# Moving the softmax normalisation flush inside an attention window, and the low-rank tail preparation behind the first output projection

## The edit

Three edits. The weight rows of the first projection and their transposes have two buffers each, not three. The flush of the previous window's normalisation is emitted at step `cc == 5` of window 0 and `cc == 7` of the other windows, not at `cc == 3`. The load of the low-rank columns and the 64 VectorE operations on them stand behind `c1` and the fence of the second projection, just ahead of the weight loads of its first group, which wait for them; the tiles `qtail`, `ktail` and `ltmp` live in that stage alone.

```diff
-    wqrows = [sbA(f"wqrows{i}", [128, D], BF16) for i in range(3)]
-    wqT = [sbA(f"wqT{i}", [128, NCH * 128], BF16) for i in range(3)]
+    wqrows = [sbA(f"wqrows{i}", [128, D], BF16) for i in range(2)]
+    wqT = [sbA(f"wqT{i}", [128, NCH * 128], BF16) for i in range(2)]
...
-        b = i % 3
+        b = i % 2
...
-                    if cc == 3 and pending_norm:
+                    if cc == (5 if w == 0 else 7) and pending_norm:
                         tok_bcast_copy = flush_norm()
                         st.tok_bcast_copy = tok_bcast_copy
...
     P.set_fence()
-    qtail = sb0("qtail", [128, NCH * 128], BF16)
-    ktail = sb0("ktail", [128, NCH * 128], BF16)
-    ltmp = sb0("ltmp", [128, NCH * 8], F32)
-    lows = sbL("lows", [128, NCH * 256], BF16)
-    tok_lows = P.dmas("gpsimd", "low", ...)
-    for h in range(H):
-        ...                       # four VectorE operations a head, to qtail and ktail
-    lows_stack.close()
...
-    P.set_fence()
     outproj_ln("c1", ctx1_d, x_d, w2_slice_1, bo_bf, dest1,
                ctx_ready=ctx1_done, w2_ready=outwT_ready, resid_ready=[],
                c_stack=c1_stack)
...
+    qtail = sb2("qtail", [128, NCH * 128], BF16)
+    ktail = sb2("ktail", [128, NCH * 128], BF16)
+    ltmp = sb2("ltmp", [128, NCH * 8], F32)
+    lows = sbL("lows", [128, NCH * 256], BF16)
     P.set_fence()
+    tok_lows = P.dmas("gpsimd", "low", ...)
+    for h in range(H):
+        ...
+    lows_stack.close()
     emit_group_weights(0)
     emit_group_weights(1)
     emit_x2t_load(0)
     emit_x2t_load(1)
```

More of the change, by code:

```diff
@@ L275, in build_program @@
     ec_order = [16, 17] + list(range(16))
-    tok_wqrow = [None, None, None]
-    tok_wqtp = [None, None, None]
-    tok_wq_used = [None, None, None]
+    tok_wqrow = [None, None]
+    tok_wqtp = [None, None]
+    tok_wq_used = [None, None]
     tok_evac = [None] * 4
@@ L670, in build_program @@
     kv1_stack.close()
-    P.set_fence()
-    qtail = sb0("qtail", [128, NCH * 128], BF16)
-    ktail = sb0("ktail", [128, NCH * 128], BF16)
-    ltmp = sb0("ltmp", [128, NCH * 8], F32)
[L676 to L679, removed]
-    lows = sbL("lows", [128, NCH * 256], BF16)
-    tok_lows = P.dmas("gpsimd", "low",
-                      lows[:, :].rearrange("p (c f) -> p c f", c=NCH),
-                      wa_d[:, 5888:6144].rearrange("(c p) f -> p c f", p=128))
@@ L685, in build_program @@
-    tok_tails = []
-    prev_tail = [None, None]
-    for h in range(H):
[L688 to L702, removed]
@@ L782, in build_program @@
     ow_stack.close()
+    p2a_stack = contextlib.ExitStack()
+    sb2, ps2 = mk_alloc(p2a_stack)
     kv2_stack = contextlib.ExitStack()
@@ L787, in build_program @@
     vtok2 = sbKV2("vtok2", [128, NJ * D], BF16)
-    p2a_stack = contextlib.ExitStack()
-    sb2, ps2 = mk_alloc(p2a_stack)
-    proj2_ps = [ps2(f"proj2_ps{i}", [128, 512]) for i in range(4)]
+    qtail = sb2("qtail", [128, NCH * 128], BF16)
+    ktail = sb2("ktail", [128, NCH * 128], BF16)
+    ltmp = sb2("ltmp", [128, NCH * 8], F32)
+    lows_stack = contextlib.ExitStack()
+    sbL, _ = mk_alloc(lows_stack)
+    lows = sbL("lows", [128, NCH * 256], BF16)
+    proj2_ps = [ps2(f"proj2_ps{i}", [128, 512]) for i in range(4)]
@@ new lines, in build_program @@
+    P.set_fence()
+    tok_lows = P.dmas("gpsimd", "low",
+                      lows[:, :].rearrange("p (c f) -> p c f", c=NCH),
+                      wa_d[:, 5888:6144].rearrange("(c p) f -> p c f", p=128))
+    tok_tails = []
+    prev_tail = [None, None]
+    for h in range(H):
+        qlo = lows[:, :].rearrange("p (c f) -> p c f", c=NCH)[:, :, h * 8:(h + 1) * 8]
+        klo = lows[:, :].rearrange("p (c f) -> p c f", c=NCH)[:, :, 128 + h * 8:128 + (h + 1) * 8]
+        qta = qtail[:, :].rearrange("p (c f) -> p c f", c=NCH)[:, :, h * 8:(h + 1) * 8]
+        kta = ktail[:, :].rearrange("p (c f) -> p c f", c=NCH)[:, :, h * 8:(h + 1) * 8]
+        lt = ltmp[:, :].rearrange("p (c f) -> p c f", c=NCH)
+        td = P.do("vector", (lambda v, klo=klo, qlo=qlo, lt=lt: v.tensor_sub(lt, klo, qlo)),
+                  waits=[tok_lows, tok_m01b] + prev_tail, inc="ve")
+        tdm = P.do("vector", (lambda v, lt=lt, h=h: v.tensor_scalar_mul(lt, lt, m01b[:, h:h + 1])),
+                   waits=[td], inc="ve")
+        tq = P.do("vector", (lambda v, qta=qta, qlo=qlo, lt=lt: v.tensor_add(qta, qlo, lt)),
+                  waits=[tdm], inc="ve")
+        tk = P.do("vector", (lambda v, kta=kta, klo=klo, lt=lt: v.tensor_sub(kta, klo, lt)),
+                  waits=[tdm], inc="ve")
+        tok_tails += [tq, tk]
+        prev_tail = [tq, tk]
@@ L791, in build_program @@
+    lows_stack.close()
     wagrp = [sb2(f"wagrp{i}", [128, NCH * GF * 128], BF16) for i in range(2)]
+    SW2 = 512
+    NW2 = S // SW2
     x2t_win = [sb2(f"x2t_win{i}", [128, NCH * SW2], BF16) for i in range(2)]
     vstage2 = sb2("vstage2", [128, SW2], BF16)
[L795 to L801, removed]
+    chunks = [("k", h) for h in range(H)] + [("v", h) for h in range(H)] + \
+             [("q", h) for h in range(H)]
@@ L802, in build_program @@
+    ngroups = len(chunks) // GF
+    tok_wagrp = [None, None]
+    tok_grp_used = [None, None]
     tok_x2w = [None, None]
@@ L819, in emit_x2t_load, with emit_group_weights @@
                               waits=[tok_x2w_used[wbx], x2t_j_tok[4 * w + 3], x2t_j_tok[4 * w + 2]])
+    grp_weight_toks = [None] * ngroups
+    def emit_group_weights(gi):
+        gb = gi % 2
+        grp = chunks[gi * GF:(gi + 1) * GF]
+        kind = grp[0][0]
+        h0 = grp[0][1]
+        wg = wagrp[gb]
+        wg4 = wg[:, :].rearrange("p (c g f) -> p c g f", c=NCH, g=GF)
+        if kind == "v":
+            tok_w = P.dmas("gpsimd", f"wag{gb}", wg4,
+                           wa_d[:, 3840 + h0 * 128: 3840 + (h0 + GF) * 128]
+                           .rearrange("(c p) (g f) -> p c g f", p=128, g=GF),
+                           waits=[tok_grp_used[gb]] + tok_tails)
+            grp_weight_toks[gi] = [tok_w]
+        else:
+            base = 1920 if kind == "k" else 0
+            for g_in in range(GF):
+                tok_w = P.dmas("gpsimd", f"wag{gb}", wg4[:, :, g_in, 0:120],
+                               wa_d[:, base + (h0 + g_in) * 120: base + (h0 + g_in + 1) * 120]
+                               .rearrange("(c p) f -> p c f", p=128),
+                               waits=[tok_grp_used[gb]] + tok_tails)
+            tailsrc = qtail if kind == "q" else ktail
+            tok_tc = P.do("vector", (lambda v, wg4=wg4, tailsrc=tailsrc, h0=h0: v.tensor_copy(
+                wg4[:, :, :, 120:128],
+                tailsrc[:, :].rearrange("p (c f) -> p c f", c=NCH)[:, :, h0 * 8:(h0 + GF) * 8]
+                .rearrange("p c (g f) -> p c g f", g=GF))),
+                waits=[tok_w] + tok_tails + [tok_grp_used[gb]], inc="ve")
+            grp_weight_toks[gi] = [tok_w, tok_tc]
+    emit_group_weights(0)
+    emit_group_weights(1)
     emit_x2t_load(0)
```

## The program it belongs to

```python
# layer norm over the last axis, without weights, eps 1e-5
def attn1(x):                       # (8, 2048, 2048), 16 heads of 128, one shared K and V head
    qkv = x @ Wqkv_w.T + Wqkv_b     # q: 2048 columns, k: 128, v: 128
    p = softmax(causal(q @ k.T / sqrt(128)))
    return (p @ v) @ out_w.T + out_b

def attn2(x):                       # 16 heads of 128, each with its own K and V
    f = x @ (Wa * col_scale)        # Q_std, K_std: 120 per head; V: 128; Q_low, K_low: 8 per head
    q_tail = where(w_rec > 0.1, K_low, Q_low)
    k_tail = where(w_rec > 0.1, Q_low, K_low)
    Q, K = concat(Q_std, q_tail), concat(K_std, k_tail)
    return (softmax(causal(Q @ K.T / sqrt(128))) @ V) @ Wp

x = layernorm(x + attn1(x))
x = layernorm(x + attn2(x))
```

## The kernel as it stood

| | |
|---|---|
| time, median of 2 runs | 3856.7 us (3845.71 to 3867.69) |
| profiled execution, its own time | 3857.3 us |
| its span, slowest core (the others from 3764.5) | 3855.8 us |
| TensorE matmul busy | 2932.8 us (76%) |
| ScalarE, VectorE busy | 1039.9 us, 992.0 us |
| first projection, 0 to 531 us | TensorE busy 325.1 us, granted clock 0.76 |
| first attention, 531 to 1505 us | TensorE busy 716.6 us, granted clock 0.74 |
| to the first matmuls of `c1`, 1505 to 1546 us | TensorE busy 0.7 us |
| `c1`, 1546 to 1802 us | TensorE busy 249.8 us, granted clock 0.99 |
| to the second projection, 1802 to 1852 us | TensorE busy 0.3 us |
| second projection, 1852 to 2672 us | TensorE busy 710.1 us, granted clock 0.93 |
| second attention, 2672 to 3584 us | TensorE busy 702.9 us, granted clock 0.77 |

### Profiler output for the unedited kernel

The page is one execution under the profiler, slowest core; times in us unless marked ns, Lnnn a source line. Parts: engine busy times, 40 slices in busy tenths (PEclk is TensorE's granted clock), DMA queues, the critical chain, the costliest instruction groups (busy, mean ns, idle before and its releaser), DMA issues.

```text
span 3855.8 us, 32301 instructions; the slowest of 8 cores (3764.5 to 3855.8 us)
## 1 busy us (share of the span) xinstructions
PE 2932.8 (76%) x10566; PEld 986.6 (26%) x10566; DVE 992.0 (26%) x1751; ACT 1039.9 (27%) x1850; POOL 109.5 (3%) x174
## 2 busy tenths in 40 slices
PE   1577773787787784996799777888877777788598
PEld 0232320111121111342344333333111111111243
DVE  0111122434434434332000000000444344444243
ACT  0000012443443442232111111112444444444121
POOL 1000000000000000000000000001000000000100
PEclk8777766777787776998899888998877778777799
DMA  9533257000000001899887667996000000000654
GB/s 142 106 66 68 60 100 120 21 15 20 21 16 21 20 16 24 194 251 209 135 182 181 135 155 149 179 200 164 21 15 21 21 16 21 20 21 11 149 191 142
DMA packets 516113, 348.68 MB, mean 90 GB/s; under 512 B 347760, under 2 KB 497264, under 8 KB 507760
## 3 DMA queue, kind: packets, MB, share of 16 engines
q10 hardware_dynamic: 174336, 167.78, 15.1%
q1 hardware_dynamic: 248672, 119.05, 12.6%
q0 software_dynamic: 92944, 59.79, 12.4%
HBM read 287.33 MB, written 75.50 MB: 94 GB/s over the span
## 4 chain that ended last, share of the span: by engine, by line
PE 60%; DMA 20%; DVE 11%; issue 4%; ACT 2%; SPq 1%; POOL 1%; DVEq 0%; ACTq 0%; POOLq 0%
PE proj_ps L837 9%; PE proj_ps L301 8%; DMA vtok<-vstage 8%; PE c1op_ps L599 6%; PE c2op_ps L599 6%; PE a2c_ps L519 5%; PE a2l_ps L516 5%; PE a1l_ps L516 5%; PE a1c_ps L519 5%; DVE a2recl L530 4%; DVE a1recl L530 4%; PE a2s_ps L490 3%; PE a1s_ps L490 3%; PE a2bc_ps L403 2%; PE a1bc_ps L403 2%
## 5 line engine op out<-in xcount | busy, mean ns | idle before, releaser
L837 PE MATMUL proj_ps<-x2t_win,wagrp 128*128 128x512 bf16 x3072 | 710.4, 395 | 162.2 <-DMA x2t_win<-x2t_spill 57.9
L499 ACT ACTIVATE a1ptile<-a1s_ps,a1mbias 128x512 bf16<-128x512 f32 (+3 forms) x640 | 384.8, 623 | 405.5 <-PE a1s_ps L490 401.4
L499 ACT ACTIVATE a2ptile<-a2s_ps,a2mbias 128x512 bf16<-128x512 f32 (+3 forms) x640 | 384.8, 623 | 342.6 <-PE a2s_ps L490 338.1
L301 PE MATMUL proj_ps<-xT,wqT 128*128 128x512 bf16 x1152 | 323.7, 454 | 169.9 <-DMA wqT<-wqrows 97.2
L837 PEld LDWEIGHTS proj_ps<-x2t_win,wagrp 128*128 128x128 bf16 x3072 | 308.4, 101 | 564.2 <-issue 234.2
L516 PE MATMUL a1l_ps<-a1ptile,ones_c 128*1 128x512 bf16 (+3 forms) x640 | 258.0, 403 | 118.5 <-DVE a1ptile L505 100.1
L516 PE MATMUL a2l_ps<-a2ptile,ones_c 128*1 128x512 bf16 (+3 forms) x640 | 253.7, 396 | 68.6 <-DVE a2ptile L505 49.8
L519 PE MATMUL a1c_ps<-a1ptile,vtok 128*128 128x512 bf16 (+3 forms) x640 | 263.4, 412 | 0.0
L519 PE MATMUL a2c_ps<-a2ptile,vtok 128*128 128x512 bf16 (+3 forms) x640 | 259.9, 406 | 0.0
L490 PE MATMUL a1s_ps<-a1qh,kt 128*128 128x512 bf16 (+3 forms) x640 | 242.7, 414 | 0.4 <-ACT a1mbias L449 0.4
L490 PE MATMUL a2s_ps<-a2qh,kf 128*128 128x512 bf16 (+3 forms) x640 | 240.0, 410 | 0.4 <-ACT a2mbias L449 0.4
(11 more groups left out here) (134 smaller groups left out, 1771.9 us busy)
## 6 DMA issues: line engine op xcount, KB each, us to landing
x2t_win<-x2t_spill ACTq DMA_DIRECT2D x48, 2048.0 KB, 10.5
qf_spill<-qstage SPq DMA_DIRECT2D x128, 128.0 KB, 2.2
c1x_win<-x ACTq DMA_DIRECT2D x16, 1024.0 KB, 10.8
x_spill<-c1y_rows SPq DMA_DIRECT2D x16, 1024.0 KB, 10.4
c2x_win<-x_spill ACTq DMA_DIRECT2D x16, 1024.0 KB, 12.4
out<-c2y_rows SPq DMA_DIRECT2D x16, 1024.0 KB, 8.3
wagrp<-wa POOLq DMA_DIRECT2D x32, 480.0 KB, 18.5
wqrows<-wqkv POOLq DMA_DIRECT2D x18, 512.0 KB, 5.9
```

The source lines that it names most:

```text
L301: last = t.matmul(pst[:, :], wq_b[:, c * 128:(c + 1) * 128], xT[:, c * S + w * 512: c * S + (w + 1) * 512], start=(c == 0), stop=(c == NCH ...
L499: s.activation(ptile[sb_i][:, 0:n], sp[:, (q0 - w * 512):(q0 - w * 512) + n], AF.Exp, bias=mbias[:, hb:hb + 1])),
L837: last = t.matmul(pst[:, :], wg[:, c * (GF * 128) + g_in * 128: c * (GF * 128) + (g_in + 1) * 128], x2t_win[wbx][:, c * SW2:(c + 1) * SW2] ...
```

## Forecast, written ahead of the run

The prediction took TensorE to set the pace in both attention stages. Its terms, -45 - 100 + 35 - 1 - 10, gave about -120 us, or 3740 us; it predicted 3745 us, range 3660 to 3840.

## On the chip

New time over old: 0.9583, so faster.

| | before | after |
|---|---|---|
| time, median of all runs | 3863.0 us (10 runs, 3843.9 to 4016.7) | 3708.3 us (11 runs, 3687.7 to 3940.6) |
| ratio of the times | 1 | 0.9583, 95% interval 0.9556 to 0.961 |
| granted clock, cores of the profiled run | 0.814 to 0.837 | 0.842 to 0.860 |
| first attention, median of the 8 cores | 940 us | 883 us |
| second attention, median of the 8 cores | 892 us | 833 us |

The lengths run from the first to the last score matmul of a stage. The gap ahead of `c1` runs from the last score matmul of the first attention, the gap behind `c1` from its last matmul, each to the first matmul of the next stage.

A forecast was written before the change was run, and what follows sets the result against it.

The forecast's parts named there:

- The three terms forecast for the flush: Both attention stages: 45 us of waits and 100 us of low clock saved, 35 us lost at w == 0.
- The waits: L403, windows 2 and 3: broadcast at cc == 7 finds its reciprocal done, 0.7 us for each of 64 windows, 45 us.
- The clock: After L403 waits, granted clock falls to 1.2 GHz; avoiding it saves 1.6 us per window, 100 us, likely but not certain.
- The rival that the forecast named: Float32 broadcast on a single row lowers the clock anywhere: about 3835 us, no change; chance of within 2% 0.39.
- The loss at window 0: At w == 0 broadcast, reciprocal and next head's bias chain stand behind four short matmuls: 32 x 1.1 = 35 us lost.
- The tails: 33 us gained at first output projection; about 32 us lost before second projection's weights, whose first load shortens about 10 us.
- The two buffers: First projection: two buffers for three change nothing, since the transposes wait in the queue behind the spills.

## Looking back

### Why the prediction was right

The forecast was 3745 us, faster by over 2% as the likeliest case, from a flush worth about 110 us and little else. The time came out at 3708 us, ratio 0.9583 (0.9556 to 0.961).

**The main cause is the moved flush, and most of its gain is the clock.** With that one line changed in the kernel before, the ratio was 0.9691 (0.9661 to 0.9721), 3.1 of the 4.2 points, and the two attention stages took 886 and 834 us instead of 940 and 892; with all three edits they took 883 and 833. The three terms forecast for the flush, -45 us for the waits, -100 us for the clock and +35 us at window 0, came to -110; the stages lost 57 and 59 us, 116 in all. Of these, 102 us are busy time of the same matmuls (697 and 698 us before, 647 and 646 after), which ran more often at 2.4 GHz.

**The waits came out as forecast.** The reciprocal's waits in windows 2 and 3, less what the exponential still holds, were put at 45 us. On core 5 TensorE stood idle ahead of the broadcast for 75.5 us before and 26.6 us after, 49 us less. A reading was off by little: the 36.4 and 36.8 us hold 3.7 us each ahead of the stage's last flush, so a window's wait was 1.02 us and not 1.1. In the changed kernel the same wait would cost more. Put back there alone, without the broadcast, it made the stages 41 and 40 us longer, 36 and 35 of them in the wait itself, while the exponential's 0.3 us at the broadcast stayed.

**The clock: the amount was right, the mechanism was not.** The forecast was that the wait for the reciprocal lets the granted clock fall to 1.2 GHz, at a cost of 1.6 us for each of 64 windows (its own figures, 4 us with 0.61 us for 0.39, give 1.4). With the wait back alone, 452 waits of 0.91 to 1.54 us at full clock were followed by no fall, and the run's clock was 0.857 to 0.863. With wait and broadcast back together at step 3 of windows 2 and 3, with no more waiting in sum, all 493 that began at full clock were followed by a fall, the stages were 39 and 43 us longer still and the clock of the run was 0.826: 82 us for the clock. So in these windows the fall takes the wait and the float32 broadcast behind it, two matmuls on a single row. That the sum came so near 100 us is in part luck: not every fall went (108 of the 256 heads keep one where the third window begins), and an earlier rise of the clock in the second window, which the forecast did not price, went the other way.

**The rival that the forecast named is wrong as it stood.** It said that the broadcast lets the clock fall wherever it stands. At step 7 of windows 2 and 3, amid full-size matmuls, none of 508 broadcasts was followed by a fall. In the kernel before, 160 of the 256 broadcasts at step 3 of window 1 ran at full clock after at most 0.30 us of waiting, within about 1 us of the clock's rise, and no fall followed these in the next 5 us. A broadcast at step 3 of windows 2 and 3 without any wait was not tried. There is something in the rival all the same: at step 7 of window 1, where that window's last, short matmuls follow, the broadcast has no wait to speak of (0.09 us) and the 108 falls come within 6 us behind it; with this broadcast back at step 3 of window 1 they were gone.

The Trainium skill, in "TensorE: Matmul & The Clock Gate", section "A second HAM failure mode: psum-queue depth-cycling", tells of a kernel in which short idle times of TensorE between groups of matmuls were frequent enough to make the clock swing between its two levels, at a cost in throughput. The trace agrees that the clock swings between 0.50 and 1.00 here, about three times a head before the change; but idle times of up to 1.54 us, two in a head, were not enough on their own.

**A term that was missing.** In window 1 TensorE never waited for its reciprocal, and the forecast gave the move there no price of its own. With that window's broadcast alone put back to step 3, the stages took 28 and 27 us more, because it stood in the stretch after the bias chain and held back the rise of the clock: 9.3 us after the next head's first score matmul instead of 4.1 (medians). That is its price beside the other edits. In the kernel before, the broadcast of window 1 found the full clock more often, and the rise came after 5.4 us on the mean, against 4.1 after the change; so its share of the measured gain is smaller.

**The loss at window 0 came as forecast.** It was put at 35 us, since the reciprocal and the next head's chain now stand behind four more matmuls. In the trace the wait ahead of that chain grew from 4.4 to 5.4 us a head, and with window 0's flush put back alone the stages were 15 and 18 us shorter, 32 us.

**The parts do not add up.** Put back one at a time, windows 2 and 3 cost 163 us and window 1 cost 54, and window 0 gave 32; that makes 185, and the whole change of the stages is 116. Where one broadcast stands changes the clock that the next one finds, as in window 1 above, and the length of the next wait: ahead of the third window's broadcast it was 1.02 us before and 1.65 us with windows 2 and 3 alone put back. A gain of one edit here is only valid beside the others.

**The tails were a wash in the two gaps, as forecast, with two sizes off.** The gap ahead of `c1` shrank from 50 to 17 us, the 33 us forecast. The gap behind it was to grow by 22 us and grew by 37 over all cores, by about 32 on cores 0, 1, 4 and 5. The weight load did shorten (32.28 to 20.70 us), but the low-rank load went from 9.14 to 21.08 us; its time had been carried over from a place where nothing ran beside it.

**What the forecast left out.** About 42 us, the difference between the flush alone and all three edits, were not in the sum. The two buffers were to change nothing; in the profiles the first projection is some 6 us shorter with them. In the second projection the profile of the flush alone had 834 to 845 us and kernels with the tails moved had mostly 805 to 835 us. Which edit gives how much, and why, is not settled: with flush and tails and three buffers the ratio was 0.9665 (0.9609 to 0.9721), which overlaps both that of the flush alone and that of all three edits.

### What to carry to other kernels

Where TensorE's granted clock falls and rises within a stage, look not only at how long it waits, but at what it does right after: a float32 matmul on a single row behind a wait cost here as much again as the wait (39 and 43 us a stage beside 41 and 40), and one in the stretch after a stall held back the clock's rise. Put such matmuls amid full-size ones, and their operands' producers far ahead, but not where a serial chain stands behind them. When a load is moved to another place in the program, price it by what runs beside it there.

### What the runs showed of the hardware that was not expected

- Waits of 0.91 to 1.54 us in the midst of bf16 matmuls left the granted clock at 1.00, 452 times of 452; waits of 1.01 to 1.65 us followed by a float32 broadcast on one row (1.09 us at full clock) were followed by a fall, 493 times of 493, to 0.50 within about 2 us in the one shown.
- Such a broadcast at step 7 of the third and fourth window, behind 0.30 us of waiting, was followed by no fall, 508 times of 508.
- After the bias chain the clock rose about 4 us after the next head's first score matmul, and about 9 us after it with such a broadcast in between, which takes 2.07 us at the low level.
- The second projection, the same matmuls in all kernels, took 805 to 845 us. With the flush alone it took 834 to 845 us on all eight cores; in the profile of the kernel before 808 to 819. What makes the difference no run isolated.
